# Attention in plain fp32 on two row halves of the array, in place of split fp32r products

## The diff under test

All parts of type fp32r go; projections, scores and the product with v are single fp32 matmuls. `QS` holds q of both heads of a pair on the 128 partitions, `QX` the same with the 64-partition halves exchanged by DMA (`KS`, `KX` likewise: 4 transfers for a pair, where 9 in three stages were). For one unit, the first half of the keys is multiplied on partitions 0 to 63 and the second half on partitions 64 to 127, into two PSUM banks. The product with v has 64 output partitions, those of its head. ScalarE copies the even turned chunks, VectorE the odd ones; ScalarE copies the outputs into `o_t`. Four buffers for turned chunks replace three. The projection of v is made for each pair by itself, and the list of events has new times for the projections.

```diff
-PTS = 3
+PTS = 4
...
-                q = Q[j][h][:, i * P:(i + 1) * P]
-
-                width = (i + 1) * P
-                for c in range(0, width, CH):
-                    cols = slice(c, c + max(2 * P, min(CH, width - c)))
-                    pe.matmul(scores[n % 2][:, cols], q, K_hi[j][h][:, cols], start=True, stop=False)
-                    last = pe.matmul(scores[n % 2][:, cols], q, K_lo[j][h][:, cols], start=False, stop=True)
-                last.then_inc(s_sr, 1)
+                A, B = slice(0, DH), slice(DH, P)
+                own, other = (QS[j], KS[j]), (QX[j], KX[j])
+                first, second = (other, own) if h else (own, other)
+                half = (i + 1) * DH
+                rows = slice(i * P, (i + 1) * P)
+
+                pe.matmul(scores[n % 2][:, 0:half], first[0][A, rows], first[1][A, 0:half], start=True, stop=True)
+                pe.matmul(scores[n % 2][:, CH:CH + half], second[0][B, rows], second[1][B, half:2 * half],
+                          start=True, stop=True).then_inc(s_sr, 1)
...
-                pe.matmul(outs[:, out], v, hi[:, cols], start=(j == 0), stop=False)
-                pe.matmul(outs[:, out], v, lo[:, cols], start=False,
-                          stop=(j == 4 * (G % 2) + 3)).then_inc(s_pv, 1)
+                pe.matmul(outs[h * DH:(h + 1) * DH, cols], V[pair][:, j, h * DH:(h + 1) * DH], pt[m % PTS][:, cols],
+                          start=(j == 0), stop=(j == 4 * (G % 2) + 3)).then_inc(s_pv, 1)
...
-                        last = split3(pe, misc[:], (w_hi[:, k, cols], w_lo[:, k, cols]),
-                                      (xt_hi[:, k, c * CH:(c + 1) * CH], xt_lo[:, k, c * CH:(c + 1) * CH]),
-                                      k == 0, k == DK - 1)
+                        last = pe.matmul(misc[:], w[:, k, cols], xt[:, k, c * CH:(c + 1) * CH],
+                                         start=(k == 0), stop=(k == DK - 1))
...
-                nc.scalar.copy(hi[:, cols], turned[m % 2][:, out]).then_inc(s_th, 1)
+                cols = chunk_cols(m)
+                nc.scalar.copy(pt[m % PTS][:, cols], turned[m % 2][:, cols]).then_inc(s_tc[0], 1)
...
-                nc.scalar.copy(o_lo[:], outs[DH:P, :]).then_inc(s_ol, 1)
+                nc.scalar.copy(o_t[j][rows, g * CH:(g + 1) * CH], outs[rows, :]).then_inc(s_os, 1)
...
-                nc.vector.tensor_tensor(lo[:, cols], turned[m % 2][:, out], hi[:, cols].bitcast(F32),
-                                        ALU.subtract).then_inc(s_tl, 1)
+                nc.vector.tensor_copy(pt[m % PTS][:, cols], turned[m % 2][:, cols]).then_inc(s_tc[1], 1)
```

More of the change, by code:

```diff
@@ L648, in attention @@
         xn_all = sb("xn2", [P, 4, DM])
[L649 to L653, removed]
+        xt = sb("xt_a", [P, DK, SEQ])
+        w = sb("w_turn", [P, DK, WCOLS])
         near = [sb(f"near{n}", [P, SEQ]) for n in range(HEADS)]
         wo = [sb(f"wo{j}", [P, DM]) for j in range(BODY)]
[L658 to L664, removed]
+        QS = [sb(f"qs{j}", [P, SEQ]) for j in range(BODY)]
+        QX = [sb(f"qx{j}", [P, SEQ]) for j in range(BODY)]
+        KS = [sb(f"ks{j}", [P, SEQ]) for j in range(BODY)]
+        KX = [sb(f"kx{j}", [P, SEQ]) for j in range(BODY)]
+        MOVES = 4
+        V = [sb(f"v{j}", [P, NB, P]) for j in range(BODY)]
         probs = [[sb(f"probs{g}{r}", [P, (4 * g + r + 1) * P]) for r in range(4)] for g in range(2)]
[L666 to L670, removed]
+        pt = [sb(f"pt{i}", [P, CH]) for i in range(PTS)]
         low = sb("low", [P, UNITS])
@@ L707, in attention @@
         s_tr = sem("turned_ready")
-        s_th = sem("turned_high_ready")
-        s_tl = sem("turned_low_ready")
+        s_tc = [sem(f"turned_copied{i}") for i in range(2)]
         s_pv = sem("pv_done")
-        s_ol = sem("out_low_ready")
-        s_os = sem("out_sum_ready")
+        s_os = sem("out_copied")
         TURNS = NPAIR // BODY
@@ L719, in attention @@
         NCH = len(chunks)
+        PAR = NCH // 2
         first_of = [chunks.index((G, 0)) for G in range(GROUPS)]
-        tasks = ([("k", 1, 0), ("k", 1, 1), ("q", 1, 0), ("q", 1, 1)]
+        tasks = ([("k", 1, 0), ("k", 1, 1), ("q", 1, 0), ("q", 1, 1), ("v", 1, 0), ("v", 1, 1)]
                  + [("wo", n, 0) for n in range(4)]
-                 + [("k", 0, 0), ("k", 0, 1), ("q", 0, 0), ("q", 0, 1)] + [("v", c, 0) for c in range(4)])
-        NHEAD = 8
+                 + [("k", 0, 0), ("k", 0, 1), ("q", 0, 0), ("q", 0, 1), ("v", 0, 0), ("v", 0, 1)])
+        V1, WO = 4, 6
+        NHEAD = 6
         MISC = len(tasks)
@@ L743, in attention @@
             timed += [(t + after - 0.05, "out", G)]
[L744 to L749, removed]
+        whens = [1.3, 2.7, 4.1, 5.5, 7.1, 8.0, 40.9, 41.7, 42.5, 43.3,
+                 17.3 - SPAN, 18.7 - SPAN, 20.1 - SPAN, 21.5 - SPAN, 23.4 - SPAN, 25.2 - SPAN]
+        timed += [(when, "misc", m) for m, when in enumerate(whens)]
         norm = [(8.6, "stats", 0), (9.6, "rstd", 0), (10.6, "normalize", 0), (12.3, "x_turn", 0), (12.9, "x_turn", 1),
@@ L800, in head_index, with main_index, chunk_cols, halves @@
             return b * BMISC + TURNX + k * MISC + m - (MISC - NHEAD)
-        def chunk_buffers(m):
+        def main_index(b, k, m):
+            return b * BMISC + TURNX + NHEAD + k * MISC + m
+        def chunk_cols(m):
             G, j = chunks[m]
[L805 to L808, removed]
+            return slice(max(0, j - 4 * (G % 2)) * P, CH)
+        def halves(ap, half):
+            return ap.rearrange("p (b n) -> p b n", b=2)[:, :, 0:half]
         block = ctx.enter_context(nc.Block())
@@ L814, in _ @@
             sp.dma_start(ident[:], a["ident"]).then_inc(s_c, 16)
-            sp.wait_ge(s_go, 5)
+            sp.wait_ge(s_go, 3)
             with sp.Fori(0, BATCH) as b:
@@ L821, in double @@
                     A, B = slice(0, DH), slice(DH, P)
-                    K, q = (K_hi[j], K_lo[j]), Q[j]
                     sp.wait_ge(s_mf, index + 2)
[L824 to L835, removed]
+                    for own, other in ((KS[j], KX[j]), (QS[j], QX[j])):
+                        sp.dma_start(other[B], own[A]).then_inc(s_dup[j], 16)
+                        sp.dma_start(other[A], own[B]).then_inc(s_dup[j], 16)
                 def load_near(it, turn, j):
@@ L852, in early @@
                     else:
-                        sp.wait_ge(s_mf, b * BMISC + TURNX + NHEAD + (turn - 1) * MISC + 3 + 2)
-                    sp.dma_start(w_raw[:], a["w_qkv"][bass.ds(turn, 1)].rearrange(
+                        sp.wait_ge(s_mf, main_index(b, turn - 1, V1 + 1) + 2)
+                    sp.dma_start(w[:], a["w_qkv"][bass.ds(turn, 1)].rearrange(
                         "o p k n -> (o p) k n")).then_inc(s_wl, 16)
                     load_near(it, turn, 0)
-                    double(it, 0, head_index(b, turn, 11))
+                    double(it, 0, head_index(b, turn, 13))
                 def main(turn):
@@ L861, in main @@
                     load_near(it, turn, 1)
-                    double(it, 1, b * BMISC + TURNX + NHEAD + turn * MISC + 3)
-                    sp.wait_ge(s_mf, b * BMISC + TURNX + NHEAD + turn * MISC + 7 + 2)
+                    double(it, 1, main_index(b, turn, 3))
+                    sp.wait_ge(s_mf, main_index(b, turn, WO + 3) + 2)
                     for j in range(BODY):
@@ L879, in _ @@
             for n in range(HEADS):
-                nc.gpsimd.memset(near[n][:, 0:SEQ - NEAR], 0.0)
-            nc.gpsimd.memset(xn_all[:, 0], 0.0).then_inc(s_go, 1)
-            pool.sem_inc(s_vs, 1)
+                last = nc.gpsimd.memset(near[n][:, 0:SEQ - NEAR], 0.0)
+            last.then_inc(s_go, 1)
             pool.wait_ge(s_go, 3)
-            nc.gpsimd.tensor_copy(last_hi[:], xn_all[:, 0]).then_inc(s_go, 1)
-            nc.gpsimd.tensor_copy(last_lo[:], xn_all[:, 0]).then_inc(s_go, 1)
-            pool.wait_ge(s_go, 5)
             def rstd_of(batch, _):
@@ L899, in scale @@
                                         ALU.mult).then_inc(s_nm, 1)
[L901 to L911, removed]
             def none(*_):
                 pass
-            run_windows(pool, "pool", {"rstd": rstd_of, "scale": scale, "w_low": w_low, "v_low": v_low, "misc": none, "no_misc": none})
+            run_windows(pool, "pool", {"rstd": rstd_of, "scale": scale, "misc": none, "no_misc": none})
         @block.tensor
@@ L920, in _ @@
             pe.wait_ge(s_c, 16)
-            pe.wait_ge(s_go, 5)
+            pe.wait_ge(s_go, 3)
             pe.sem_inc(s_tr, NCH)
@@ L938, in scores_of @@
                 if n % (UNITS // BODY) == 0:
-                    q_done = b * BMISC + TURNX + NHEAD + k * MISC + 3 if j else head_index(b, k, 11)
+                    q_done = main_index(b, k, 3) if j else head_index(b, k, 13)
                     pe.wait_ge(s_mf, q_done + 2)
@@ L957, in turn_probs @@
                     pe.wait_ge(s_nm, it * UNITS + 4 * G + 4)
-                pe.wait_ge(s_tl, it * NCH + m + 1)
```

(137 more changed lines are left out.)

11 lines of the change are left out of this document (removed).

## What the kernel has to compute

```python
q = jnp.einsum('bte,fe->btf', x, Wq).reshape(b, t, H, D).transpose(0, 2, 1, 3)   # H = 16, D = 64
k = jnp.einsum('bte,fe->btf', x, Wk).reshape(b, t, H, D).transpose(0, 2, 1, 3)
v = jnp.einsum('bte,fe->btf', x, Wv).reshape(b, t, H, D).transpose(0, 2, 1, 3)
attn = jnp.einsum('bhtd,bhsd->bhts', q, k) * scale
attn = attn + bias.transpose(2, 0, 1)[None]
attn = jnp.where(causal[None, None], -jnp.inf, attn)
attn = jax.nn.softmax(attn, axis=-1)
out = jnp.einsum('bhts,bhsd->bhtd', attn, v).transpose(0, 2, 1, 3).reshape(b, t, H * D)
return jnp.einsum('btf,ef->bte', out, Wo)
```

## Baseline

| | before |
|---|---|
| time, median of 3 | 2380.14 us (2378.15 to 2383.38) |
| span of the profiled execution | 2379.1 us |
| TensorE matmul busy | 1960.6 us (82%) |
| TensorE weight load busy | 1609.2 us (68%) |
| VectorE busy | 1494.2 us (63%) |
| ScalarE busy | 1232.4 us (52%) |
| GpSimd busy | 659.1 us (28%) |

### Its profile

How to read it: one execution, slowest core, us unless ns; L and a number is a source line. 1 busy time by engine, 2 the same in 40 slices (tenths; PEclk the granted TensorE clock), 3 DMA queues, 4 the chain that set the end, 5 groups by cost and what they waited for, 6 DMA issues and landing times. The chain is left out here.

```text
span 2379.1 us, 40695 instructions
## 1 busy us (share of the span) xinstructions
PE 1960.6 (82%) x10738; PEld 1609.2 (68%) x10739; DVE 1494.2 (63%) x3450; ACT 1232.4 (52%) x2773; POOL 659.1 (28%) x765
## 2 busy tenths in 40 slices
PE   7787685469899889999889989889989870999991
PEld 4465473358778777778777778778778640888881
DVE  5566676347778877777877777877778753122212
ACT  2533422147667666667666667667667630233330
POOL 1112222223332332332332332332332315000005
PEclk9797897589999999999999999999999985999996
DMA  8000000042422422422422432432422205333225
GB/s 274 0 0 0 0 0 0 24 98 50 98 71 45 99 71 47 99 71 45 98 72 47 95 71 48 95 72 49 98 71 45 45 4 189 102 104 114 87 85 153
DMA packets 87254, 168.42 MB, mean 71 GB/s; under 512 B 18839, under 2 KB 62648, under 8 KB 85688
## 3 DMA queue, kind: packets, MB, share of 16 engines
q1 hardware_dynamic: 72648, 152.83, 24.9%
q0 software_dynamic: 3072, 8.39, 1.1%
q10 hardware_dynamic: 11376, 5.41, 0.9%
HBM read 134.21 MB, written 21.89 MB: 66 GB/s over the span
## 5 line engine op out<-in xcount | busy, mean ns | idle before, releaser
L898 POOL TENSOR_SCALAR probs<-probs,recip 128x128 f32<-128x128 f32 (+7 forms) x512 | 383.7, 751 | 930.8 <-DVE recip L1128 930.2
L1036 ACT ACTIVATE probs<-scores,low 128x128 f32<-128x128 f32 (+7 forms) x512 | 381.7, 746 | 138.5 <-DVE low L1123 78.1
L1123 DVE CUSTOM_DVE_ANT_0 scores<-scores,near 128x128 f32<-128x128 f32 (+7 forms) x512 | 390.2, 762 | 12.9 <-PE scores L951 6.1
L1044 ACT CAST pt_hi<-turned 128x512 fp32r<-128x512 f32 (+2 forms) x640 | 333.3, 521 | 120.1 <-PE turned L961 109.9
L1133 DVE TENSOR_TENSOR pt_lo<-turned,pt_hi 128x512 fp32r<-128x512 f32 (+2 forms) x640 | 385.2, 607 | 12.4 <-ACT pt_hi L1044 9.5
L961 PE MATMUL turned<-ident,probs 128*128 128x128 f32 x2304 | 383.3, 275 | 7.3 <-DVE pt_lo L1133 6.8
L980 PE MATMUL outs<-pt_hi,v 128*128 128x512 f32 (+2 forms) x640 | 283.6, 443 | 84.1 <-DVE o_t L1139 55.5
L961 PEld LDWEIGHTS turned<-ident,probs 128*128 128x128 f32 x2304 | 285.0, 141 | 60.3 <-DVE pt_lo L1133 18.7
L950 PE MATMUL scores<-k_hi,q 128*128 128x512 f32 (+2 forms) x768 | 285.4, 372 | 23.5 <-issue 14.7
L951 PE MATMUL scores<-k_lo,q 128*128 128x512 f32 (+2 forms) x768 | 264.9, 353 | 0.0
L981 PE MATMUL outs<-pt_lo,v 128*128 128x512 f32 (+2 forms) x640 | 235.8, 368 | 0.0
(11 more groups left out here) (223 smaller groups left out, 3556.5 us busy)
## 6 DMA issues: line engine op xcount, KB each, us to landing
weights<-in_w_moe SPq DMA_DIRECT2D x41, 2048.0 KB
k_hi<-k_hi SPq DMA_DIRECT2D x96, 256.0 KB, 2.9
k_lo<-k_lo SPq DMA_DIRECT2D x96, 256.0 KB, 4.3
w_raw<-in_w_qkv SPq DMA_DIRECT2D x16, 768.0 KB, 4.5
near<-bias_rows SPq DMA_DIRECT2D x64, 128.0 KB, 2.1
q_swap<-q SPq DMA_DIRECT2D x32, 256.0 KB, 4.9
q<-q SPq DMA_DIRECT2D x32, 256.0 KB, 4.2
q<-q_swap SPq DMA_DIRECT2D x32, 256.0 KB, 3.0
```

The lines of the kernel that those rows point to most:

```text
L898: nc.gpsimd.tensor_scalar(rows[:], rows[:], recip[:, n:n + 1], 1.0, ALU.mult, ALU.mult).then_inc(s_nm, 1)
L1036: nc.scalar.activation(probs[g][r][:], scores[n % 2][:, 0:width], ACT.Exp, bias=low[:, n:n + 1], scale=-1.0, accum_out=total[:, n:n + 1]). ...
L1044: nc.scalar.copy(hi[:, cols], turned[m % 2][:, out]).then_inc(s_th, 1)
L1123: nc.vector.tensor_tensor_reduce(cols, cols, near[n // NB][:, SEQ - width:], 1.0, 3.0e38, ALU.add, ALU.min, low[:, n:n + 1]).then_inc(s_lo ...
```

## A guess before measuring

The prediction took TensorE to set the pace at about 86 us a turn; 15.8 us less with overlapping score halves, against 6 us for shape changes, gave about 10 us a turn, 160 us in all: 2215 us, range 2120 to 2330.

## Measured

Change in run time: +14.7%.

| | before | after |
|---|---|---|
| time, median of 4 | 2379.64 us (2378.15 to 2383.38) | 2730.89 us (2728.93 to 2737.16) |
| ratio | 1 | 1.1475, 95% interval 1.1458 to 1.1492 |
| TensorE matmul busy | 1960.6 us | 2441.2 us |
| VectorE busy | 1494.2 us | 1165.4 us |
| ScalarE busy | 1232.4 us | 1002.6 us |

The account below looks back on a forecast made before the run.

Parts of the forecast that it names:

- some 160 us below: Whole kernel: net saving of about 10 us a turn over 16 turns, 160 us in all.
- The price of plain fp32: TensorE matmuls: plain fp32 at 0.25 us for 256 columns, 488 ns for 512, about as much as two fp32r passes.
- a turn that was to lose 15.8: TensorE work per turn: 15.8 us less if the two 64-row score halves overlap, before charging changes of shape.
- 16.9 becomes 15.7 us a turn: Probability-value product on TensorE: about 16.9 us a turn falls to 15.7 in plain fp32.
- 11.1 to 6.9: Projections of q and k: 48 x 0.23 = 11.1 us a turn become 16 x 0.43 = 6.9.
- The overlap of the two row halves: Scores, 17.9 us a turn: about 9.6 if both 64-row halves run at the same time, else about 17.
- The changes of shape: TensorE array: about 144 changes per turn between full, 64 rows and 64 columns, guessed at 40 ns each, 6 us.
- The evidence for a dear change of shape: Product with v right after a transpose: 0.32 us to next start, 0.09 more than elsewhere; the 40 ns guess lies below.
- The way to slower that was named: Halves run one after the other, shape changes cost 0.09 us each: 88 us more, 2470 us; chance of slower 0.11.
- Its saving of 7.5 us a turn without overlap: TensorE work per turn: 7.5 us less if the two score halves do not run at the same time.
- Waits on other engines: TensorE's waits for ScalarE and VectorE should not grow much, as each loses half of the 640 block copies.

## Review

### Why the prediction was wrong

The measured 2730.89 us are 351 us above the time before, where some 160 us below were forecast. The main cause is that TensorE, the engine that limited the kernel, was given longer work in two ways of similar size: passes in plain fp32 that cost more than the fp32r passes they replace (about 250 us by an estimate, below), and changes of the array's shape around nearly every matmul (309 us measured). Undoing only the 64-column shape of the product with v brought the time to 2594.7 us (136 us back); putting that product into two fp32r passes as well brought it to 2444.1 us (151 us more); together 287 of the 351 us. Three fp32r passes for the q and k projections brought 24 to 29 us more, 2415.08 us.

**The price of plain fp32 was wrong by half; this step alone turns the sign.** The prediction divided busy time by the number of records (128.8 us / 512 = 0.25 us for 256 columns, 0.488 us for 512) and concluded that plain fp32 costs about two fp32r passes. The source has half as many matmuls as there are records (256 output projections left 512 records): each plain fp32 matmul leaves two. With no change of shape around it one of 512 columns measured 0.86 us, against 0.23 for an fp32r pass: four passes, not two. At the full clock (granted 1.00, 2.4 GHz) 0.86 us for 512 columns is 4 cycles a column. The product with v (two fp32r passes before) therefore doubled its passes instead of keeping them, and the projections (three before) lost a third instead of gaining one. In the prediction's own terms, doubling what it gave plain fp32 a turn (6.9 for q and k, 3.7 for v, 15.7 for the product, 9.6 for the scores) adds 35.9 us to a turn that was to lose 15.8. The term "16.9 becomes 15.7 us a turn" for the product came out as 360 us becoming 601 us over 16 turns, 22.5 to 37.6 us, the steps to other shapes included; q and k came out as 12.9 to 14.9 us a turn where 11.1 to 6.9 was said. An estimate from 0.86 us and 0.23 us and the columns of a turn puts the passes of product, scores and projections at about 51.5 us before and 67.4 after, 250 us over 16 turns.

**The overlap of the two row halves was right.** Their records start within 0.01 us of each other, and with both halves on the same 64 rows the kernel took 2975.63 us, 245 us more. But each half in plain fp32 takes four passes' time, so that overlap about makes good the doubled price and the scores gain nothing: 309 us before, 355 after.

**The changes of shape were counted well and priced far too low.** The prediction took 144 a turn at 40 ns each, a guess, 6 us a turn; the trace counts about 128. With all shapes made full, in a kernel that makes the two halves of the scores one after the other and has the same passes, the time fell from 2975.63 to 2666.77 us: 309 us, or 19 us a turn, 0.15 us for a change. A change is paid on both sides. The last record ahead of it lasts 0.09 us longer to the next start: 0.52 us for 512 columns against 0.43. The first one behind it lasts 0.05 us longer for the 64-column product (0.48 us) and 0.10 for scores on 64 rows (0.53 us). The weight load goes with the second part: within one shape it starts about 0.1 us or more ahead of its matmul, across a change it starts with it. The Trainium skill's page "TensorEngine Tiling (Array Packing)", section "Key Properties", says that changing the tiling mode drains the TensorE and that different tiles can run matmuls in parallel. The traces fit both: the 0.09 us ahead of each change, and the two halves within 0.01 us; the prices come from the runs alone.

**The evidence for a dear change of shape was misread.** The prediction saw a product last 0.32 us behind a transpose, 0.09 us more than elsewhere, and used it to bound the price of a change. No shape changes there: both are on the full array. The product merely starts early: the four transposes ahead of it take 0.36 us, where they take 0.43 ahead of a plain fp32 product. That 0.09 us is also what a change costs on its near side is luck.

**The way to slower that was named had half of it.** It had the change of shape at 0.09 us, but with halves that run one after the other and too cheap passes, 2470 us. The halves overlapped, and the passes cost more. Its saving of 7.5 us a turn without overlap also leaves out the 0.9 us that the prediction's own figures give the scores (17.9 to 17); that changes little.

**Waits on other engines did not grow; right, and they shrank.** The sum had no term for this. TensorE's idle time in the stage fell from 172 to 42 us, as VectorE and ScalarE had less to do for it (in 200 us of the stage 83 and 79 us busy, where 149 and 137 were). That 130 us is why the loss is 351 us and not about 480: the terms of TensorE's own work add up to 482 us more. The two causes come to some 560 us by the figures above. Part of what lies between is probably the clock, granted at 0.96 on average over the stage before (in part at 1.2 GHz) and at 1.00 (2.4 GHz) after, so that the work before was longer for it; no run shows that share alone.

What stays open: the row change by itself was only measured without overlap (110 us, with the 64-column product in place). The trace of the overlapped pair shows the same prices, 0.53 and 0.52 us for its records of 512 columns against 0.43 in the full shape, but no run took its changes away alone.

### What to carry to other kernels

Before pricing a matmul from a row, compare the row's count with the number of matmuls in the source, and take the distance between starts of whole written matmuls: here a plain fp32 one was two records and four fp32r passes. Splitting the scores over the two row halves was worth 245 us here, but each switch between full, row-half and column-half shapes is paid on both sides; with about 0.15 us a switch, the 64-column product, which had no partner to overlap with, was a pure loss of 136 us. A longer distance from one start to the next is a cost only if the record before it is not shorter by as much. Relieving engines that are not the limit brings only the limit's idle time: 130 us here, less than what the limit was charged.

### What was not expected of the hardware

Plain fp32 transposes leave one record for each (2304 in the source and in the trace), at 0.11 us for 128 columns, while plain fp32 matmuls leave two records, at 0.43 us for 512 columns each. The first fp32r pass behind transposes took 0.32 us and the next 0.23 us, in the kernel before and with the product put into two fp32r passes alike; it starts some 0.08 us early, and the last transpose is as much shorter. A score matmul on 64 rows alone took no less time than one on 128 rows: with 320 columns, and behind a product of another shape, the first of two that run one after the other took 0.64 us to the next start on either number of rows.
